# Attention stage: the projection's bias moved into the mixed matrix, the local weights normalised by one broadcast product, the MLP's bias added later for the last images

### Which function is being tuned?

```python
h = layer_norm(x, norm1_g, norm1_b)
q = h @ Wq.T;  kv = h @ Wkv.T            # 8 heads of 16 channels, k = v = kv
# head 0: windows of 32 queries against 96 keys, softmax over the keys
lout = local_attn(lq, lk, lv)
# heads 1 to 7: linear attention
qs = softmax(q, axis=-1) * d ** (-0.5)   # over the 16 channels of a head
ks = softmax(k, axis=-2)                 # over the tokens
ctx = einsum('bhnd,bhne->bhde', ks, v);  gout = einsum('bhnd,bhde->bhne', qs, ctx)
y = concatenate([lout, gout]) @ Wproj.T + bproj
x = x + y
h2 = layer_norm(x, norm2_g, norm2_b)
m = gelu(h2 @ W1.T + b1) @ W2.T + b2
return x + m                             # t = t + this, then the experts
```

### What was edited?

The projection's bias is no longer added to `u`. It is written once into rows 16 to 31 of a matrix that is zero elsewhere, the rows of the mixed matrix that head 1 meets, and added when the mixed matrix leaves its bank; a head's softmax over its 16 channels sums to one, so the product holds the bias. The two products of a normalisation become one with a broadcast factor. The MLP's bias is added in the same place as before for images up to 5, and for the last two just before the result is added.

```diff
--- before.py
+++ after.py
@@ -164,7 +164,7 @@
         sc_d2 = sb("sc_d2", [P, TILES])
         col = sb("col", [P, 12])
         N1G, N1B, N2G, N2B, BRED, BUP = 0, 1, 2, 3, 4, 5
-        bproj_row = sb("bproj_row", [P, P])
+        bproj_head = sb("bproj_head", [P, P])
         bdown_row = sb("bdown_row", [P, P])
         upH = sb("upH", [P, MLP], F32R)
         upL = sb("upL", [P, MLP], F32R)
@@ -312,7 +312,8 @@
                     load_x(1)
                     sp.dma_start(sel, consts[:, C_END:C_ALL].rearrange("p (t c) -> p t c", c=P)).then_inc(S["sel_loaded"], 16)
                     sp.dma_start(cst[:, C_FIRST:C_END], consts[:, C_FIRST:C_END]).then_inc(rest_loaded, 16)
-                    sp.dma_start(bproj_row[:, :], bproj.rearrange("(a c) -> a c", a=1).to_broadcast([P, P])).then_inc(rest_loaded, 16)
+                    sp.wait_ge(S["bordered"], 2)
+                    sp.dma_start(bproj_head[HD:2 * HD, :], bproj.rearrange("(a c) -> a c", a=1).to_broadcast([HD, P])).then_inc(rest_loaded, 16)
                     sp.dma_start(bdown_row[:, :], b_down.rearrange("(a c) -> a c", a=1).to_broadcast([P, P])).then_inc(rest_loaded, 16)
                     for b in range(2, BATCH):
                         sp.wait_ge(S["x_turned"], b - 1)
@@ -492,7 +493,10 @@
                         for g in range(STEPS):
                             if has(1) and g in (13, 15):
                                 low_part((13, 15).index(g))
-                    pool.memset(norm[1][:, :, :], 0.0).then_inc(S["bordered"], 1)
+                    pool.memset(bproj_head[:, :], 0.0)
+                    pool.memset(norm[1][:, :, :], 0.0)
+                    pool.drain()
+                    pool.sem_inc(S["bordered"], 1)
                     pool.wait_ge(S["bordered"], 2)
                     images(pool, step)
 
@@ -775,7 +779,7 @@
             BY_DVE = [["QK0", "QK1", "QK2", "QK3"], ["S0", "S1", "CTX", "S2", "S3", "MIX"], ["Y0", "Y1"]]
             S = {name: sem("a_" + name) for name in
                  ("done0", "done1", "done2", "act_read0", "act_read1", "act_read2", "dve_read0", "dve_read1", "dve_read2", "bordered",
-                  "ht_ready", "kv_ready", "kmax_ready", "ek_ready", "u_raw", "u_ready", "q_exp", "q_inv", "qs_ready",
+                  "ht_ready", "kv_ready", "kmax_ready", "ek_ready", "u_ready", "q_exp", "q_inv", "qs_ready",
                   "s_shift", "s_exp", "s_inv", "s_ready", "down_added", "chain")}
 
             def w(eng, name, count):
@@ -1074,17 +1078,13 @@
                         for j in range(BT):
                             t = now * BT + j
                             ins = pool.tensor_scalar(u[now % 2][:, j, :], tok[:, t, :], sc_a[:, t:t + 1], sc_b[:, t:t + 1], ALU.mult, ALU.add)
-                        ins.then_inc(S["u_raw"], 1)
-                        w(pool, "u_raw", now + 1)
-                        pool.tensor_tensor(u[now % 2][:, :, :], u[now % 2][:, :, :],
-                                           bproj_row[:, :].rearrange("p (a c) -> p a c", a=1).to_broadcast([P, BT, P]),
-                                           ALU.add).then_inc(S["u_ready"], 1)
+                        ins.then_inc(S["u_ready"], 1)
 
                     def normalise(m):
                         w(pool, "s_inv", 4 * now + m + 1)
-                        for j in (2 * m, 2 * m + 1):
-                            ins = pool.tensor_scalar(sm[now % 2][:, j, :], sm[now % 2][:, j, :], linv[:, j:j + 1], None, ALU.mult)
-                        ins.then_inc(S["s_ready"], 1)
+                        mine = sm[now % 2][:, 2 * m:2 * m + 2, :]
+                        pool.tensor_tensor(mine, mine, linv[:, 2 * m:2 * m + 2].rearrange("p (h a) -> p h a", a=1).to_broadcast([P, 2, SPAN]),
+                                           ALU.mult).then_inc(S["s_ready"], 1)
 
                     def q_out(m):
                         w(pool, "q_inv", 4 * new + m + 1)
@@ -1093,6 +1093,7 @@
                         pool.tensor_tensor(q4, q4, r.to_broadcast([P, 2, HEADS - 1, HD]), ALU.mult).then_inc(S["qs_ready"], 1)
 
                     def add_down():
+                        w(pool, "u_ready", old + 1)
                         own = tok[:, old * BT:(old + 1) * BT, :]
                         pool.tensor_tensor(own, own, bdown_row[:, :].rearrange("p (a c) -> p a c", a=1).to_broadcast([P, BT, P]),
                                            ALU.add).then_inc(S["down_added"], 1)
@@ -1105,7 +1106,7 @@
 
                     if now is not None:
                         residual()
-                    if old is not None:
+                    if old is not None and n < BATCH - 1:
                         add_down()
                     if n == BATCH:
                         between()
@@ -1122,6 +1123,8 @@
                         q_out(2)
                         q_out(3)
                     if old is not None:
+                        if n >= BATCH - 1:
+                            add_down()
                         add_result()
                 for n in range(-1, BATCH + 1):
                     step(n, at_step(n))
@@ -1221,7 +1224,8 @@
                         done(dve, "MIX", now)
                         if now >= 2:
                             done(dve, "Y1", now - 2)
-                        read(1, dve.tensor_scalar(mixs[now % 2][:, :], bank(n, "MIX")[:, 0:P], kinv[:, 0:1], None, ALU.mult))
+                        read(1, dve.scalar_tensor_tensor(mixs[now % 2][:, :], bank(n, "MIX")[:, 0:P], kinv[:, 0:1], bproj_head[:, :],
+                                                         ALU.mult, ALU.add))
 
                     def add(c):
                         done(dve, f"Y{c}", old)
```

### Where does the old version spend its time?

How to read it: one execution, slowest core, us unless ns; L and a number is a source line. 1 busy time by engine, 2 the same in 40 slices (tenths; PEclk the granted TensorE clock), 3 DMA queues, 4 the chain that set the end, 5 groups by cost and what they waited for, 6 DMA issues and landing times.

```text
span 831.7 us, 20250 instructions
## 1 busy us (share of the span) xinstructions
PE 750.2 (90%) x5349; PEld 639.4 (77%) x5349; DVE 613.2 (74%) x2017; ACT 462.3 (56%) x1260; POOL 458.6 (55%) x519
## 2 busy tenths in 40 slices
PE   4898898838899999979999999999989999999992
PEld 2333333317799999967899799999989999999992
DVE  5699999867799999865778866655535656688885
ACT  4233333216777777635667556676666555566661
POOL 1111111104879898982167776577777764466662
PEclk9899999979999999989999999999999999999996
DMA  6001000013000000002011112322323432356664
GB/s 195 26 27 50 26 0 0 1 39 96 2 2 2 1 2 2 2 0 69 2 42 53 55 54 71 92 85 81 86 76 87 108 84 66 101 155 172 185 185 130
DMA packets 60360, 52.23 MB, mean 63 GB/s; under 512 B 9613, under 2 KB 53349, under 8 KB 60261
## 3 DMA queue, kind: packets, MB, share of 16 engines
q1 hardware_dynamic: 50688, 33.24, 15.2%
q0 software_dynamic: 8448, 17.45, 6.1%
q10 hardware_dynamic: 1124, 0.34, 0.2%
HBM read 28.30 MB, written 22.69 MB: 61 GB/s over the span
## 4 chain that ended last, share of the span: by engine, by line
PE 65%; DVE 7%; issue 2%; ACT 2%; DMA 1%; POOL 0%; SPq 0%; DVEq 0%; POOLq 0%; ACTq 0%
PE bank L1563 10%; PE bank L1912 7%; PE bank L1536 5%; PE bank L1549 5%; PE bank L1538 5%; PE bank L1537 5%; PE bank L829 3%; PE bank L863 2%; PE bank L1521 2%; PE bank L1895 2%; PE bank L1896 2%; PE bank L1897 2%; PE bank L1868 2%; PE bank L892 2%; PE bank L894 2%
## 5 line engine op out<-in xcount | busy, mean ns | idle before, releaser
L1467 POOL DMA_INDIRECT mixed<-yt,sidx x136 | 131.3, 965 | 88.8 <-ACT yt L1621 55.1
L1563 PE MATMUL bank<-w2T,hmt 128*128 (+1 forms) x816 | 114.0, 276 | 0.0
L639 DVE TENSOR_TENSOR res<-bank,norm 128x512 f32<-128x512 f32 x144 | 95.1, 685 | 19.6 <-PE bank L391 17.8
L1563 PEld LDWEIGHTS bank<-w2T,hmt 128*128 128x128 f32 (+1 forms) x816 | 102.3, 192 | 0.1
L1640 DVE TENSOR_TENSOR hm<-bank,sl 128x342 f32<-128x342 f32 x136 | 69.8, 513 | 37.1 <-ACT sl L1588 34.2
L489 POOL TENSOR_TENSOR redu<-redu_full,redu 32x512 fp32r<-32x512 f32 x16 | 20.2, 1277 | 129.6 <-ACT redu L461 129.6
L1634 DVE TENSOR_TENSOR xl<-bank,xh 128x128 fp32r<-128x128 f32 x136 | 39.3, 289 | 64.8 <-ACT xh L1583 61.6
L391 PEld LDWEIGHTS bank<-redu,w_taps 128*128 128x128 f32 x144 | 24.8, 190 | 73.5 <-DVE res L639 44.9
L1318 POOL DMA_INDIRECT xs<-hx,didx x64 | 61.9, 968 | 33.3 <-issue 18.9
L391 PE MATMUL bank<-redu,w_taps 128*128 128x512 f32 x144 | 63.1, 477 | 15.8 <-DVE res L639 14.1
L1588 ACT ACTIVATE sl<-bank 128x342 f32<-128x342 f32 x136 | 62.2, 458 | 16.6 <-PE bank L1538 6.0
(11 more groups left out here) (313 smaller groups left out, 2109.0 us busy)
## 6 DMA issues: line engine op xcount, KB each, us to landing
xg<-xs SPq DMA_DIRECT2D x136, 65.0 KB
res<-mixed SPq DMA_DIRECT2D x14, 512.0 KB, 4.2
stage<-in_x SPq DMA_DIRECT2D x8, 512.0 KB, 4.3
out<-tok SPq DMA_DIRECT2D x14, 256.0 KB
mixed<-yt,sidx POOLq DMA_INDIRECT x136
res<-in_L_ffn_w SPq DMA_DIRECT2D x1, 1364.0 KB, 6.8
raw<-in_L_ffn_w SPq DMA_DIRECT2D x8, 128.0 KB
w2T<-in_L_ffn_w SPq DMA_DIRECT2D x8, 128.0 KB
```

What stands on the lines that cost most here:

```text
L639: dve.tensor_tensor(prod[t].rearrange("p (h w) -> p h w", w=SIDE), tapb[g % TB][:, :].rearrange("p (h w) -> p h w", w=SIDE), norm[s][:, 16 ...
L1467: pool.indirect_dma_start(mixed, bass.IndirectOffsetOnAxis(sidx[n % RY][:, :], 0), yt[n % RY][:, :], None).then_inc(scattered[n % RS], 16)
L1563: ins = pe.matmul(y_bank(n)[:, 0:P], hmt[n % 2][0:m, k, :], w2T[0:m, c], start=(k == 0), stop=(k == len(HT) - 1))
```

### What were the times without the change?

| item of the profile | value |
|---|---|
| the profiled execution | 833.5 us, span 831.7 us |
| TensorE busy | 750.2 us (90%) |
| VectorE busy | 613.2 us (74%) |
| ScalarE busy | 462.3 us (56%) |
| GpSimd busy | 458.6 us (55%) |
| chain that ended last | TensorE 65%, VectorE 7% |
| L1079 GpSimd, bias of the projection, 128x1024 | 8 times, 2,376 ns each |
| L1086 GpSimd, one tile of local weights, 128x192 | 64 times, 772 ns each |
| L1093 GpSimd, broadcast product on q, 128x224 | 32 times, 569 ns each |
| L1097 GpSimd, bias of the MLP, 128x1024 | 8 times, 2,365 ns each |
| L1224 VectorE, mixed matrix out of its bank | 8 times, 341 ns each |

### What happened to the run time?

Change in run time: -0.75%.

The kernel after took 829.81 us, the median of four runs (828.34 to 831.81), against 836.01 us for the kernel before beside it (835.73 to 837.23): a ratio of 0.9925, 95% interval 0.9901 to 0.9948. A later timing of the same two kernels, with more runs (12 and 23), gave 834.42 against 836.48 us, a ratio of 0.9972 (0.9947 to 0.9996).

The account below looks back on a forecast made before the run. The prediction took TensorE to bound attention's steady state, with the gain at the stage's end: 835.8 - 4.1 (held operations) - 0.8 (lower clock) = 830.9 us, range 828.0 to 834.2.

Parts of the forecast that it names:

- TensorE bounds the steady state, and GpSimd's saving becomes idle time there: Attention's steady state: TensorE is busy for all 20.00 us of a stretch, so GpSimd's saved work only makes idle time.
- The bias in the mixed matrix costs nothing: Attention stage: TensorE runs the same products, and VectorE keeps one instruction in place of another.
- A normalisation saves about 0.6 us: GpSimd in the attention stage: each of four normalisations per image loses about 0.6 us.
- Both held operations are freed, 4.1 us: Attention's end: two VectorE operations of 2.30 and 2.28 us are no longer held by GpSimd additions; about 4.1 us gained.
- TensorE's waits for the last weights, about 1.1 us, go inside the same chain: Attention's end: TensorE's waits of about 1.1 us go too, mostly inside the chain before the MLP.
- A shorter pause spares 0.8 us at the lower clock: From 360 to 380 us: the shorter pause may spare part of the lower-clock stretch, 0.8 us of a possible 3.
- The gain carries to the end: MLP: TensorE is busy nearly throughout it, so the gain at its start lasts to the kernel's end.
- The way to the other side, 838 us: the additions still meet the root: Attention's end: additions still meet root operations, the clock falls elsewhere, the MLP starts later: 838 us; slower by over 0.2%: 0.04.

### Why was the prediction right, and which term was off?

The main cause: the change freed VectorE at the end of the attention stage. There it computes the root for the scales of the second layer norm, in 19 operations on 128x48 elements. In the kernel before, two of them took 2.29 and 2.28 us because each stood beside a 2.36 us GpSimd addition and ended with it; alone they take 0.19 us. The MLP's first product waited for that chain. After the change one operation is held (2.45 us) instead of two, and the product comes at 366.38 us instead of 369.28. That is 2.0 us of the gain; another 0.8 us is that GpSimd's normalisations no longer stand beside the root, where they made four more of its operations longer. Measured from VectorE's last result addition before the root to the MLP's first product, the stretch fell from 14.41 to 11.64 us. Moving only those additions away, with all of GpSimd's work kept as before, shortened it by 3.0 us (to 11.40) and took the kernel from 836.25 to 832.71 us. So it is not the work removed that pays but what stands beside the root.

- *TensorE bounds the steady state, and GpSimd's saving becomes idle time there.* Right. GpSimd lost 40.2 us of work, and from 300 to 340 us TensorE is busy 40.00 of 40 us in both kernels. In the two profiles TensorE reaches the same product before the last image at 354.44 and 354.32 us.
- *The bias in the mixed matrix costs nothing.* Right: VectorE's instruction that writes the matrix takes 342 ns in both kernels.
- *A normalisation saves about 0.6 us.* In size right: two products of 772 ns became one of 828 ns, 0.72 us less.
- *Both held operations are freed, 4.1 us.* This is the term that was mis-sized: with what went and came beside it, it is 2.8 us. The step that failed: it expected the root to reach its two slow operations about when GpSimd's addition ended, as if only those two could be held. It had the addition's end right (near 358, measured 357.87 us), but it set no price on the root's start, which falls together with the addition's: the two wait for the same VectorE instruction and start within 0.02 us of each other, so the root's first operation is held for 2.45 us. That takes back 2.2 of the 4.2 us. It also left out the 0.8 us of the four smaller delays. With that addition moved behind the root, the first operation took 0.24 us and the stretch fell by another 1.43 us; then TensorE's last results came to bound it (a wait of 0.68 us).
- *TensorE's waits for the last weights, about 1.1 us, go inside the same chain.* Right: they are gone with it and give nothing of their own. Where GpSimd's normalisations stayed slow and only the collision was removed, these waits stayed (1.10 us), and with the root out of the way VectorE waited 1.08 us for TensorE's last results.
- *A shorter pause spares 0.8 us at the lower clock.* In kind it is borne out, in size not pinned down. From 370 to 385 us the granted clock was 0.95 on average instead of 0.84. It was 0.85 and 0.86 in the two other profiles whose stretch stayed near 14 us, and 0.93 to 1.00 in the three others whose stretch was 10.2 to 11.6 us and lay at the same place. TensorE's first 300 products of the MLP took 46.2 us instead of 47.1, and 46.1 in a second profile of the kernel after, although its first product ran as slowly as before (0.79 us). But over all eight profiles of the two kernels and their variants the long stretches gave 46.3 to 47.1 us and the short ones 45.3 to 46.7, so they overlap.
- *The gain carries to the end.* Right in the two profiles first taken, one of each kernel: the lead of 3.8 us after the MLP's first 300 products is still 3.69 us at TensorE's last one. It isn't so in every execution. The next 600 products took 81.0 to 81.1 us in four profiles and 82.7 to 82.8 in four; the kernel after is once among each. The granted clock from 475 to 490 us was 0.89 in the first four and 0.77 in the others.
- *The way to the other side, 838 us: the additions still meet the root.* One did. The MLP still started earlier, since one held operation costs less than two.

The predicted 830.9 us is close to the measured 829.8, but partly by luck: a collision of 2.2 us that it didn't see is made up for by what it didn't count: 0.8 us of smaller delays, 1.5 us in the last transfers, and spread. From the last result addition before the root to TensorE's last product, the two profiles of the kernel after are 3.56 and 2.34 us shorter than the one of before, ratios of 0.9957 and 0.9972. The first timing gave 0.9925 (0.9901 to 0.9948), more than the traces account for; the second gave 0.9972 (0.9947 to 0.9996), which covers both. In the two profiles first taken, 1.5 us of the 5.2 between the spans lies in the last transfers, behind TensorE's last product; that tail was 15.8 us before, and 14.3 and 15.2 us in the two profiles of the kernel after, so it varies without any change. The rest of the spread is at least partly the granted clock in the first 230 us, where the same kernel once lost 7.16 us against its other profile. Whether the change also moves the odds of those stretches wasn't tested; no run says that it does.

What the parts are worth, by the same stretch, in us:

| kernel | GpSimd beside the root | root | rest | stretch |
|---|---|---|---|---|
| before | normalisations, two additions | 9.20 | 5.21 | 14.41 |
| before, with those two additions moved | normalisations | 4.99 | 6.41 | 11.40 |
| before, with the MLP's bias later | two additions | 8.49 | 5.21 | 13.70 |
| after, with the MLP's bias early | two additions | 8.59 | 5.21 | 13.80 |
| after, with the projection's bias on GpSimd | one addition | 6.43 | 5.20 | 11.63 |
| after | one addition | 6.43 | 5.21 | 11.64 |
| after, with that addition moved | nothing | 4.23 | 5.98 | 10.21 |

The root's length follows what stands beside it, and the rest stays at 5.2 us, but for the two kernels where TensorE's last results are late. The broadcast normalisation and the move give the gain together: one gets GpSimd there early enough, the other leaves one addition beside the root where there were two.

The mechanism agrees with the Trainium skill, "SBUF — State Buffer", section "Who interferes with whom": a VectorE instruction with two SBUF inputs contends with a GpSimd instruction that reads SBUF. The section says the same of an instruction in a two-port mode, such as tensor_scalar can take, and that the one issued first keeps the shared ports for its whole length. The runs here show it as 0.24 us against 2.45 us for the first root operation, the same instruction with and without the addition beside it. Beside a normalisation the hold was shorter than the section says. In the kernel before, the same operation started 0.03 us after a normalisation that took 0.78 us, took 0.50 us itself, and so ended 0.25 us ahead of it; why isn't shown. The section also says that a VectorE instruction with at most one SBUF input, outside those modes, doesn't contend; here the statistics (0.87 us for four) and an instruction that reads a PSUM bank and one SBUF tile (0.67 us) ran unchanged beside a GpSimd addition.

### What carries over to other kernels?

Look in the timeline for small VectorE operations that take as long as the GpSimd instruction beside them and end with it; on a chain that TensorE waits for, one such place costs up to the full length of the GpSimd instruction. Look also whether both wait for the same instruction: here such a pair started together in every profile that had it. Move the GpSimd instruction before taking any work off GpSimd: of 40 us of GpSimd work removed here, none paid where TensorE was busy throughout (both kernels reached the end of that part within 0.12 us of each other). And judge a change of some 4 us by a local stretch between two instructions, since the whole time of one kernel spread by 9 us.

### What was not expected of the hardware?

Back-to-back GpSimd additions hold two VectorE operations, one each, and not a train of them: 2.44 and 2.40 us with no gap between the additions. Between two additions that stood 0.14 us apart, one VectorE operation of 0.23 us came through, and the next was held for 2.40 us.

The granted clock spread more than expected on a single core. The same kernel saw a mean of 0.93 and 0.83 over its first 50 us, and 0.89 and 0.77 from 170 to 230 us, in two executions; twelve executions of it on one chip took from 829.84 to 839.23 us.
